# Token attention on one core: another order of the nine maxima units of a chunk

## The chip, the cores and the metric

One core of a Trainium2 chip runs the whole program in one launch. The metric is device time in microseconds, the median of the runs shown; lower is better. Engines are named as in the profile: PE is TensorE's matmuls and PEld its weight loads, DVE is VectorE, ACT is ScalarE, POOL is GpSimd, SP issues most of the DMAs.

## What is computed

The program holds a convolution layer with neighbourhood attention, then a layer over 2 x 2304 tokens, that is token attention followed by a gated mixture of eight experts. The change lies in the token attention:

```python
q, k, v = shape(h @ wq), shape(h @ wk), shape(h @ wv)     # 2 images, 8 heads, 2304 tokens, 48 wide
scores = jnp.einsum('bhqd,bhkd->bhqk', q, k)
scores = scores + compute_bias(rel_bias, S, S)            # depends on k - q alone
attn = jax.nn.softmax(scores, axis=-1)
out = jnp.einsum('bhqk,bhkd->bhqd', attn, v)
return out.transpose(...).reshape(B, S, 8 * 48) @ wo
```

The bias is a value per bucket of the distance between key and query. Beyond 27 tokens on either side it is constant, so only tiles of keys near the query's tile need more than one value: the near bias.

## The kernel before

There are 16 heads in all (2 images of 8). A head's 2304 queries are 6 chunks (`BANDS`) of 384 (`BAND`), a chunk is 3 tiles (`CT`) of 128 (`TILE`), and there are 18 key tiles (`KT`).

**Maxima.** The softmax needs a bound on each query's scores ahead of the exponentials. For that the scores are computed once with queries on the partitions, in single precision products of the rounded operands. A unit is one query tile against one group of six key tiles (`GROUPS` is 3), so a chunk has nine units and a head 54. `find_max` (L1264) computes a unit with two matmuls into the two banks of `a_m`; `read_max` (L1458) on DVE adds the near bias where it touches the unit (`near_parts` L1441, the additions at L1464), and reduces the 2 x 384 columns to 6 maxima (L1468). The buffer `a_m` holds one unit: PE waits for `max_read` of unit u before the matmuls of u + 1. Where the group holds the query tile itself there is an addition 128 columns wide; where it holds a neighbouring tile there is one 27 columns wide, or 54 if it holds both neighbours. So a unit has two, one or no additions. `join_max` (L1473) combines a chunk's maxima once all nine are read, and SP carries them through DRAM into a row of `a_q_lm`.

**Scores and weighing.** With keys on the partitions, the head's work is 54 slots (6 chunks of 9 pairs of key tiles). A slot's scores (`score`, L1278 and L1283) go to two of four banks of `a_s`; `add_near` (L1427, L1437) adds the near bias to up to two tiles of a slot; ACT takes the exponential (L1399); PE weighs the values with it (`weigh`, L1293).

**Order.** The slots are dealt into 30 sets (`SETS`), five per chunk: four of two slots and one of a single slot. All engines walk the same sets of a step, and a step handles head n together with the preparation of head m = n + 1. In a set PE runs, in this order: the second maxima of the set before, an output of the chunk before (in the third set of a chunk), a projection of the next head's queries or keys if `PROJ_SET` (L989) lists the set, the scores of the set's slots, the first maxima of the set, and the weighing of the slots of the set before. DVE runs: the second maxima's read, the division of the output, the split of the projection (`split_proj` L1481), the join, the near additions of the set's slots, the first maxima's read. Every engine runs its own list in order.

The maxima are ahead of the scores: the units of chunks 2 to 5 of head n are found in sets 0 to 19 of its own step, those of chunks 0 and 1 of the next head in sets 20 to 29. Chunk c's nine units fall on the nine slots of five sets, one each. Places 0, 2, 4, 6 and 8 of a chunk (the even ones) are the first maxima of their sets, found after the scores; places 1, 3, 5 and 7 are the second ones, found at the start of the next set. `max_unit(u)` (L1013) says which query tile and group stand at place u: before, group after group, and within a group the three query tiles.

A projection's three matmuls (L1260) go to the one bank `misc`, from which ACT takes the rounded part and DVE the remainder; `projected_for` says how many projections a unit needs. The twelve projections come in the order `PROJ`. In step 0 there is no head to score, and projections and maxima of head 0 stand alone.

Of the kernel before, what the change touches and what calls it, by code (L numbers as in the profile page):

```python
# [26 lines left out]
BANDS = SIDE // BROWS  # L27
# [23 lines left out]
KT = TOK // TILE  # L51
CT = BAND // TILE
# [930 lines left out]
GROUPS = KT // (2 * CT)  # L983
# [2 lines left out]
PROJ = [(1, 0), (1, 1), (0, 0), (1, 2), (1, 3), (1, 4), (1, 5), (0, 1), (0, 2), (0, 3), (0, 4), (0, 5)]  # L986
SETS = [range(PAIRS * c + j, PAIRS * c + min(j + 2, PAIRS)) for c in range(BANDS) for j in range(0, PAIRS, 2)]
SPC = len(SETS) // BANDS
PROJ_SET = [15, 16, 18, 19, 20, 21, 23, 24, 25, 26, 28, 29]  # L989
FIRST_MAX = 4 * PAIRS  # L990
QK_SET = 4
KEEP, OUT = 0, 2
# [17 lines left out]
NEAR = [(c, kt) for c in range(BANDS) for kt in range(KT) if near_cols(kt, c)]  # L1010


def max_unit(u):  # L1013

    c, rest = divmod(u, CT * GROUPS)
    group, r = divmod(rest, CT)
    return CT * c + r, group


def spot(kt):  # L1020
# [5 lines left out]
def projected_for(u):  # L1026

    qt, group = max_unit(u)
    return 1 + max(PROJ.index((0, qt // CT)), PROJ.index((1, 2 * group)), PROJ.index((1, 2 * group + 1)))
# [24 lines left out]
def attention_stage(env, x_hi, x_lo, tok, v_store, bias_store, max_store, w_head, w_o, w_f, loaded, expert_w):  # L1054
# [5 lines left out]
    with ExitStack() as ctx:  # L1060
# [62 lines left out]
        def weighs(n):  # L1123

            return n is not None and not (isinstance(n, int) and n == N)
# [5 lines left out]
        def chunk_before(n, c):  # L1131

            return (n, c - 1) if c else (n - 1, BANDS - 1)
# [29 lines left out]
        def join_at(n, m, a, g):  # L1163

            if g % PAIRS:
                return None
            c = (g - FIRST_MAX) // PAIRS - 1
            if c < 0:
                return (n, a, BANDS + c) if weighs(n) else None
            return (m, 1 - a, c) if m is not None else None  # L1170
# [83 lines left out]
        def _(pe):  # L1254
# [9 lines left out]
            def find_max(m, b, u):  # L1264
                qt, group = max_unit(u)
                for k in range(2):
                    mm = pe.matmul(m_ps[:, k, 0:BAND], q_hh[b][rows(k), tile(qt)], every_other(k_hl[b], k, group),  # L1267
                                   start=True, stop=True)
                mm.then_inc(s["max"], 1)
# [27 lines left out]
            def output(n, a, c):  # L1297

                pe.wait_ge(s["kept"], BANDS * n + c + 1)
                for k in range(CT):  # L1300
                    mm = pe.matmul(misc[:, 0, k * ZC:(k + 1) * ZC], o_f[:, tile(k)], wo_f[a][:, :], start=True, stop=True)
                mm.then_inc(s["z"], 1)

            def step(n, m, m_next, a):
# [27 lines left out]
                for i in sets(n):  # L1332
# [3 lines left out]
                    if j == OUT and has_before(n, c):  # L1336
# [4 lines left out]
                        output(pn, a if c else b, pc)  # L1341
                    if m is not None and i in PROJ_SET:
                        p = PROJ_SET.index(i)
                        if p == 0:
# [20 lines left out]
        def _(act):  # L1365
# [12 lines left out]
            def project(m, b, i):  # L1378
                which, c = PROJ[i]
                act.wait_ge(s["proj"], 2 * BANDS * m + i + 1)  # L1380
                if which:
                    act.activation(k_hl[b][:, chunk(c)], misc_cols(), ACT.Identity,
                                   bias=cst[:, C_ONE:C_ONE + 1]).then_inc(s["proj_hi"], 1)
                else:
                    act.activation(q_hh[b][:, chunk(c)], misc_cols(), ACT.Copy).then_inc(s["proj_hi"], 1)
# [18 lines left out]
            def step(n, m, m_next, a):  # L1404
# [3 lines left out]
                for i in sets(n):  # L1408
                    c, j = divmod(i, SPC)
                    if m is not None and i in PROJ_SET:  # L1410
                        project(m, b, PROJ_SET.index(i))
                    if weighs(n):
# [12 lines left out]
        def _(dve):  # L1425
# [15 lines left out]
            def near_parts(u):  # L1441

                qt, group = max_unit(u)
                parts = []
                here, bank, at = spot(qt)
                if here == group:
                    parts.append((bank, at * TILE, 0, TILE))
                before = qt > 0 and spot(qt - 1)[0] == group
                after = qt < KT - 1 and spot(qt + 1)[0] == group
                if before or after:  # L1450
                    bank, at = spot(qt - 1)[1:] if before else spot(qt + 1)[1:]
                    first = (at + 1) * TILE - REACH if before else at * TILE
                    parts.append((bank, first, TILE if before else TILE + REACH, REACH * (before + after)))
                return parts
# [26 lines left out]
            def split_proj(m, b, i):  # L1481
                which, c = PROJ[i]
                dve.wait_ge(s["proj_hi"], 2 * BANDS * m + i + 1)
                if which:
                    tiles = lambda buf: buf.rearrange("p (t x) -> p t x", x=TILE)
                    for part in range(2):

                        low = rows(1 - part)
                        mine = slice((CT * c + part) % 2, CT, 2)
                        to = tiles(k_hl[b][low, chunk(c)])[:, mine, :]  # L1490
                        ins = dve.tensor_tensor(to, tiles(misc[low, 0, 0:BAND])[:, mine, :], to.bitcast(F32), ALU.subtract)
                else:
                    ins = dve.tensor_tensor(q_lm[b][:, chunk(c)], misc_cols(), q_hh[b][:, chunk(c)].bitcast(F32),
                                            ALU.subtract)
                ins.then_inc(s["proj_lo"], 1)

            def divide(n, c):

                dve.wait_ge(s["z"], BANDS * n + c + 1)
                z = misc[:, 0, 0:CT * ZC].rearrange("p (k z) -> p k z", z=ZC)  # L1500
                dve.reciprocal(recip[:, :], z[:, :, P]).then_inc(s["recip"], 1)
                dve.wait_ge(s["recip"], BANDS * n + c + 1)
                if c or not isinstance(n, int) or n:
                    dve.wait_ge(s["added"], BANDS * n + c)
                dve.tensor_tensor(head_out[:, c % 2, :, :], z[:, :, 0:P],  # L1505
                                  recip[:, :].unsqueeze(2).to_broadcast([P, CT, P]), ALU.mult).then_inc(s["out"], 1)
# [5 lines left out]
            def step(n, m, m_next, a):  # L1512
# [11 lines left out]
                for i in sets(n):  # L1524
# [3 lines left out]
                    if j == OUT and has_before(n, c):  # L1528
                        divide(*chunk_before(n, c))
                    if m is not None and i in PROJ_SET:  # L1530
                        split_proj(m, b, PROJ_SET.index(i))
                    join = join_at(n, m, a, SETS[i][0])
# [397 lines left out]
```

## Time and profile before

| | us |
|---|---|
| median of 3 runs | 3256.55 (3253.17 to 3260.98) |
| the profiled execution | 3255.91 |
| its span in the trace | 3254.1 |
| token attention, about | 780 to 2614 of the span |

The profiled execution is one run; the time around its span is 1.8 us. Busy shares of an engine over the whole span are means over stages with different limits, so the attention is read from windows and from the timeline of one head.

### The profile page before, as it was taken

The numbers are of one execution on the slowest core, as the hardware profiler recorded it, in microseconds if no ns is written. First come the engines' busy times: TensorE is split into PE (matmuls) and PEld (weight loads), VectorE is DVE, ScalarE is ACT, GpSimd is POOL, SyncE is SP. The second block draws the span as 40 slices with busy tenths as digits, with TensorE's granted clock in tenths as the row PEclk, the third lists the DMA queues.
The fourth block names the chain that finished last, engine by engine and source line by source line (L and its number), as shares of the span: only waits on it lengthen the run. The fifth ranks groups of instructions, "written<-read, shape, count | busy, mean of one in ns | idle before, by whom it ended". The sixth has DMA issues, their size and how long they took to land. (4 is left out here: it accounts for less than half of the span.)

```text
span 3254.1 us, 53073 instructions
## 1 busy us (share of the span) xinstructions
PE 2854.6 (88%) x16684; PEld 1969.0 (61%) x16684; DVE 2019.6 (62%) x3853; ACT 1478.4 (45%) x2421; POOL 278.6 (9%) x332
## 2 busy tenths in 40 slices
PE   6678949885999999999999999999999986999999
PEld 5667848763455545545545555554555466888888
DVE  4413423324677767767777766776777657777777
ACT  2333324322444444444444544444444445555555
POOL 0000000111000000000000000000000002111111
PEclk9855965686999999999999999999999977999999
DMA  2251054014000000000000000000000000000000
GB/s 77 61 81 24 30 96 59 8 49 168 11 13 3 13 11 11 5 11 13 3 11 13 11 5 11 13 3 11 13 4 8 1 1 1 6 5 5 5 5 5
DMA packets 112844, 71.69 MB, mean 22 GB/s; under 512 B 80128, under 2 KB 106560, under 8 KB 111848
## 3 DMA queue, kind: packets, MB, share of 16 engines
q1 hardware_dynamic: 110056, 59.14, 8.2%
q0 software_dynamic: 2304, 9.44, 2.2%
q8 instruction: 125, 2.05, 0.4%
q14 instruction: 71, 0.58, 0.1%
q10 hardware_dynamic: 288, 0.48, 0.0%
HBM read 47.67 MB, written 21.36 MB: 21 GB/s over the span
## 5 line engine op out<-in xcount | busy, mean ns | idle before, releaser
L1399 ACT ACTIVATE a_p<-a_s,a_bias_s 128x768 f32<-128x768 f32 (+1 forms) x912 | 743.9, 864 | 716.4 <-PE a_s L1283 475.7
L1468 DVE TENSOR_REDUCE a_tm<-a_m 128x6 f32<-128x768 f32 x864 | 826.5, 957 | 234.4 <-PE a_m L1267 220.8
L1293 PE MATMUL a_o<-a_p,a_v 128*64 128x384 f32 x3456 | 666.5, 502 | 0.3 <-ACT a_p L1399 0.3
L1267 PE MATMUL a_m<-a_k_hl,a_q_hh 64*128 64x384 f32 x1728 | 348.9, 400 | 126.0 <-DVE a_tm L1468 109.0
L1278 PE MATMUL a_s<-a_q_hh,a_k_hl 128*128 128x384 f32 x1728 | 414.2, 357 | 7.9 <-issue 6.7
L1267 PEld LDWEIGHTS a_m<-a_k_hl,a_q_hh 64*128 64x128 f32 x1728 | 164.6, 187 | 404.7 <-DVE a_tm L1468 394.6
L1293 PEld LDWEIGHTS a_o<-a_p,a_v 128*64 128x64 f32 x3456 | 205.9, 136 | 253.3 <-issue 242.1
L1278 PEld LDWEIGHTS a_s<-a_q_hh,a_k_hl 128*128 128x128 f32 x1728 | 290.6, 189 | 72.5 <-issue 58.5
L1283 PE MATMUL a_s<-a_q_lm,a_k_hl 64*128 64x384 f32 x1728 | 281.9, 395 | 0.0
L1248 POOL TENSOR_TENSOR tok<-tok,a_ho 128x384 f32<-128x384 f32 x96 | 96.5, 1005 | 1786.2 <-DVE a_ho L1505 1786.2
L1778 DVE SCALAR_TENSOR_TENSOR e_wf<-e_g_ps,e_b,e_wf 128x384 f32<-128x384 f32 x288 | 177.8, 617 | 112.8 <-ACT e_wf L1738 86.4
L1738 ACT ACTIVATE e_wf<-e_h_ps 128x384 f32<-128x384 f32 x288 | 141.8, 492 | 224.6 <-PE e_h_ps L1700 224.6
L519 PE MATMUL n_sc<-n_q,n_k 104*128 104x60 f32 (+3 forms) x768 | 152.9, 374 | 89.5 <-DMA n_k<-qk_store 86.6
L1464 DVE TENSOR_TENSOR a_m<-a_m,a_bias_m 128x128 f32<-128x128 f32 (+2 forms) x640 | 130.1, 244 | 138.5 <-PE a_m L1267 133.9
L1784 DVE TENSOR_TENSOR e_alo<-e_wf,e_ahi 128x384 fp32r<-128x384 f32 x288 | 213.2, 740 | 0.0
L519 PEld LDWEIGHTS n_sc<-n_q,n_k 104*128 104x128 f32 x768 | 152.8, 301 | 94.4 <-DMA n_k<-qk_store 88.1
L1283 PEld LDWEIGHTS a_s<-a_q_lm,a_k_hl 64*128 64x128 f32 x1728 | 133.3, 186 | 121.1 <-issue 121.1
L1437 DVE SCALAR_TENSOR_TENSOR a_s<-a_bias_s,a_s 128x155 f32<-128x155 f32 (+2 forms) x448 | 136.8, 359 | 60.9 <-PE a_s L1283 60.4
L1745 ACT ACTIVATE e_ahi<-e_wf 128x384 fp32r<-128x384 f32 x288 | 148.7, 516 | 0.4 <-DVE e_wf L1778 0.4
L1823 POOL TENSOR_TENSOR t<-t,e_wf 128x384 f32 (+1 forms) x96 | 97.8, 1019 | 449.9 <-DVE e_wf L1792 449.9
L593 ACT ACTIVATE n_p<-n_sc,hscale 128x496 f32<-128x496 f32 x96 | 64.9, 676 | 153.6 <-PE n_sc L519 153.6
L612 DVE TENSOR_TENSOR n_olo<-n_ob,n_ohi 128x384 fp32r<-128x384 f32 x24 | 13.3, 556 | 189.8 <-ACT n_ohi L582 189.7
(231 smaller groups left out, 4241.6 us busy)
## 6 DMA issues: line engine op xcount, KB each, us to landing
n_q<-qk_store POOLq DMA_DIRECT2D x48, 192.0 KB, 14.0
n_k<-qk_store SPq DMA_DIRECT2D x48, 192.0 KB, 13.1
v_store<-v_sb SPq DMA_DIRECT2D x6, 1152.0 KB, 5.1
a_v<-v_store SPq DMA_DIRECT2D x16, 432.0 KB, 4.3
e_wf<-w SPq DMA_DIRECT2D x3, 1536.0 KB, 10.0
a_q_lm<-max_store SPq DMA_DIRECT2D x192, 1.5 KB
t<-x SPq DMA_DIRECT2D x2, 1152.0 KB, 7.2
qk_store<-c_k_hi SPq DMA_DIRECT2D x12, 192.0 KB, 1.9
```

What stands on the lines that cost most here:

```text
L519: mm = pe.matmul(dst, k_aug[:, s, tile * TILE:(tile + 1) * TILE], q[:, r:r + nr, col:col + ncol], start=True, stop=True)
L1267: mm = pe.matmul(m_ps[:, k, 0:BAND], q_hh[b][rows(k), tile(qt)], every_other(k_hl[b], k, group), start=True, stop=True)
L1278: pe.matmul(s_ps[:, 2 * (g % 2) + k, 0:BAND], k_hl[a][:, tile(2 * j + k)], q_hh[a][:, chunk(c)], start=True, stop=False)
L1283: mm = pe.matmul(s_ps[:, 2 * (g % 2) + k, 0:BAND], k_hl[a][rows(k), tile(2 * j + k)], q_lm[a][rows(k), chunk(c)], start=False, stop=True)
L1293: mm = pe.matmul(o_ps[k * HALF:(k + 1) * HALF, 0, 0:BAND], vh[a][:, 2 * j + k, :], probs[:, 2 * ring(a, g) + k, :], start=(j == 0), stop=( ...
L1399: ins = act.activation(probs[:, 2 * ring(a, g) + first:2 * ring(a, g) + last, :], s_ps[:, 2 * (g % 2) + first:2 * (g % 2) + last, 0:BAND], ...
L1437: dve.scalar_tensor_tensor(sc, bias_s[a][:, u0:u0 + near[1] - near[0]], bias_s[a][:, side:side + 1], sc, ALU.subtract, ALU.add).then_inc(s ...
L1468: dve.tensor_reduce(to, m_ps[:, :, 0:BAND].rearrange("p b (t x) -> p b t x", x=TILE), AX.X, ALU.max).then_inc(s["max_read"], 1)
L1738: act.activation(silu[:, i % 2, :], h_ps[:, i % 2, 0:BAND], ACT.Silu).then_inc(s["silu"], 1)
L1745: act.activation(a_hi[:, i % A_RING, :], a_f[:, i % A_RING, :], ACT.Copy).then_inc(s["hi"], 1)
L1778: dve.scalar_tensor_tensor(a_f[:, i % A_RING, :], g_ps[:, i % 2, 0:BAND], b3_sb[:, i:i + 1], silu[:, i % 2, :], ALU.add, ALU.mult).then_in ...
L1784: dve.tensor_tensor(a_lo[:, i % A_RING, :], a_f[:, i % A_RING, :], a_hi[:, i % A_RING, :].bitcast(F32), ALU.subtract).then_inc(s["lo"], 1)
```

## The change

`max_unit` now reads a table. For each chunk, `in_turn` sorts the nine units so that those that the near bias touches come first (by group), and deals them to the even places 0, 2, 4, 6, 8 and then to the odd ones 1, 3, 5, 7. Three or four units of a chunk are touched:

| chunk | touched places before | touched places after |
|---|---|---|
| 0 | 0, 1, 2 | 0, 2, 4 |
| 1 | 0, 1, 2, 5 | 0, 2, 4, 6 |
| 2 | 0, 3, 4, 5 | 0, 2, 4, 6 |
| 3 | 3, 4, 5, 8 | 0, 2, 4, 6 |
| 4 | 3, 6, 7, 8 | 0, 2, 4, 6 |
| 5 | 6, 7, 8 | 0, 2, 4 |

After the change the units with one addition stand at place 6 of chunk 1, 0 of chunk 2, 6 of chunk 3 and 0 of chunk 4; all other touched ones have two. Number and width of the additions are the same as before. Since units of the later groups come sooner in chunk 0, the projections move: the first six by one listed set, so that set 14 now has one and set 23 has none.

```diff
-PROJ_SET = [15, 16, 18, 19, 20, 21, 23, 24, 25, 26, 28, 29]
+PROJ_SET = [14, 15, 16, 18, 19, 20, 21, 24, 25, 26, 28, 29]
...
+def touched(qt, group):
+
+    return any(t // (2 * CT) == group for t in (qt - 1, qt, qt + 1) if 0 <= t < KT)
+
+
+def in_turn(c):
+
+    units = [(CT * c + r, group) for group in range(GROUPS) for r in range(CT)]
+    place = [None] * len(units)
+    spots = [*range(0, len(units), 2), *range(1, len(units), 2)]
+    for at, unit in zip(spots, sorted(units, key=lambda v: (not touched(*v), v[1]))):
+        place[at] = unit
+    return place
+
+
+TURNS = [unit for c in range(BANDS) for unit in in_turn(c)]
+
+
 def max_unit(u):
 
-    c, rest = divmod(u, CT * GROUPS)
-    group, r = divmod(rest, CT)
-    return CT * c + r, group
+    return TURNS[u]
```

## Rows read from the trace of the kernel before

**Rows 1.** The page: span, and the costliest groups (busy, mean ns | idle before).

```profile
span 3254.1 us, 53073 instructions
...
L1464 DVE TENSOR_TENSOR a_m<-a_m,a_bias_m 128x128 f32<-128x128 f32 (+2 forms) x640 | 130.1, 244 | 138.5 <-PE a_m L1267 133.9
```

**Rows 2.** Windows, attention's steady part: length, busy per engine, clock, DMA, GB/s.

```profile
850.00:2600.00 1750.00, 1636.74 (x9337) 892.10 (x9334) 1231.66 (x2513) 846.43 (x1157) 92.22 (x92) 1.00 0.06 9
```

**Rows 3.** Lines of PE, 850 to 2600 us: busy, mean ns | idle before.

```profile
L1278 PE MATMUL a_s<-a_q_hh,a_k_hl 128*128 128x384 f32 x1649 | 392.7, 355 | 6.7 <-issue 6.7
L1267 PE MATMUL a_m<-a_k_hl,a_q_hh 64*128 64x384 f32 x1650 | 327.5, 393 | 106.6 <-DVE a_tm L1468 90.7
```

**Rows 4.** Timeline, chunk 1, places 2 to 5: start, duration in us.

```profile
1501.11 0.34 PE L1267 MATMUL a_m<-a_k_hl,a_q_hh 64*128 64x384 f32 x2
...
1501.49 0.39 DVE L1464 TENSOR_TENSOR a_m<-a_m,a_bias_m 128x128 f32<-128x128 f32 x2 [0.26 <-PE a_m L1267]
...
1501.91 0.96 DVE L1468 TENSOR_REDUCE a_tm<-a_m 128x6 f32<-128x768 f32 x1
...
1502.93 0.44 PE L1267 MATMUL a_m<-a_k_hl,a_q_hh 64*128 64x384 f32 x2
...
1505.33 0.33 PE L1267 MATMUL a_m<-a_k_hl,a_q_hh 64*128 64x384 f32 x2
...
1507.04 0.44 PE L1267 MATMUL a_m<-a_k_hl,a_q_hh 64*128 64x384 f32 x2
```

**Rows 5.** Timeline, chunk 3 from place 2, and the matmul behind chunk 5's place 4.

```profile
1537.75 0.34 PE L1267 MATMUL a_m<-a_k_hl,a_q_hh 64*128 64x384 f32 x2
...
1537.78 0.96 DVE L1437 SCALAR_TENSOR_TENSOR a_s<-a_bias_s,a_s 128x283 f32<-128x283 f32 x3 [0.33 <-PE a_s L1283]
...
1538.64 0.95 DVE L1468 TENSOR_REDUCE a_tm<-a_m 128x6 f32<-128x768 f32 x1
...
1539.65 0.44 PE L1267 MATMUL a_m<-a_k_hl,a_q_hh 64*128 64x384 f32 x2
...
1580.86 0.44 PE L1267 MATMUL a_m<-a_k_hl,a_q_hh 64*128 64x384 f32 x2 [0.41 <-DVE a_tm L1468]
```

**Rows 6.** Timeline, chunk 4, the read at place 4 and the next maxima.

```profile
1560.19 0.95 DVE L1468 TENSOR_REDUCE a_tm<-a_m 128x6 f32<-128x768 f32 x1
...
1561.42 0.44 PE L1267 MATMUL a_m<-a_k_hl,a_q_hh 64*128 64x384 f32 x2
```

**Rows 7.** Timeline, chunk 2 from place 5 to 7, and chunk 4 places 1 and 2.

```profile
1525.93 0.44 PE L1267 MATMUL a_m<-a_k_hl,a_q_hh 64*128 64x384 f32 x2
...
1526.41 0.42 DVE L1464 TENSOR_TENSOR a_m<-a_m,a_bias_m 128x128 f32<-128x128 f32 x2 [0.54 <-PE a_m L1267]
...
1527.88 0.44 PE L1267 MATMUL a_m<-a_k_hl,a_q_hh 64*128 64x384 f32 x2
...
1529.69 0.44 PE L1267 MATMUL a_m<-a_k_hl,a_q_hh 64*128 64x384 f32 x2
...
1553.68 0.44 PE L1267 MATMUL a_m<-a_k_hl,a_q_hh 64*128 64x384 f32 x2 [0.26 <-DVE a_tm L1468]
...
1555.40 0.33 PE L1267 MATMUL a_m<-a_k_hl,a_q_hh 64*128 64x384 f32 x2
```

**Rows 8.** Timeline, chunk 0 places 5 to 8, and chunk 4 places 7 and 8.

```profile
1487.03 0.44 PE L1267 MATMUL a_m<-a_k_hl,a_q_hh 64*128 64x384 f32 x2
...
1489.28 0.34 PE L1267 MATMUL a_m<-a_k_hl,a_q_hh 64*128 64x384 f32 x2
...
1491.63 0.44 PE L1267 MATMUL a_m<-a_k_hl,a_q_hh 64*128 64x384 f32 x2 [0.57 <-DVE a_tm L1468]
...
1493.36 0.34 PE L1267 MATMUL a_m<-a_k_hl,a_q_hh 64*128 64x384 f32 x2
...
1564.96 0.45 PE L1267 MATMUL a_m<-a_k_hl,a_q_hh 64*128 64x384 f32 x2
...
1566.91 0.44 PE L1267 MATMUL a_m<-a_k_hl,a_q_hh 64*128 64x384 f32 x2 [0.59 <-DVE a_tm L1468]
```

## Prediction

> **What bounds the kernel now.** I read the page first. The span is 3254.1 us [rows 1], and the profiled execution took 3255.91 us, 0.64 under the median of the runs shown (3256.55). Then I asked for busy time by stretch. The token attention covers some 1,830 us; its steady part, 1,750 us, has TensorE busy for 1,636.7 us, VectorE for 1,231.7 and ScalarE for 846.4 [rows 2]. TensorE sets the pace there and still stands idle for 113 us. The view by lines of that stretch says for whom: 106.6 us stand ahead of the maxima matmul L1267, nearly all of it released by VectorE's read of the unit before (L1468). The score matmuls wait 6.7 us, none of it for an exponential [rows 3]. So a head takes what TensorE's work takes plus the waits at L1267, about 7 us per head, and the change can act only through these.
>
> The two banks of `a_m` hold one unit, so maxima matmul u+1 starts only after read u. What hides read u is TensorE's work between the two. Behind a first maxima (even place) that is the weighing of the slots of the previous set, four matmul pairs, or two at place 0. Behind a second maxima (odd place) it is the scores of the next set, with an output or a projection ahead of them in some sets. I therefore went through the timeline of one steady head (1476 to 1591 us) place by place, and took each interval from one maxima matmul to the next. A place is named by chunk and place, c3p2.
>
> **What a touched unit costs at an even place.** VectorE works in its program's order: near additions of the scores (L1437), then the unit's own additions (L1464), then the reduction. Three cases.
>
> Prompt: VectorE is free when the unit's matmul ends. An untouched unit has the interval 1505.33 to 1507.04 = 1.71 us; a touched one 1501.11 to 1502.93 = 1.82 [rows 4]. The two additions put the reduction off by 0.42 (1501.49 to 1501.91), of which 0.31 falls into the weighing and 0.11 shows. With 54 columns instead of 27 in the second addition the pair is busy 0.42 rather than 0.39 [rows 7], so I take 0.45 and 0.14 there.
>
> Backlogged: the set has three or four near additions, and they start only when the scores are there (at c3p2 after 0.33 us of waiting for L1283). The untouched read at c3p2 so starts at 1538.64, 0.89 after its matmul began, ends at 1539.59, and the next maxima matmul starts 0.06 later, its own interval already 1.90 [rows 5]. No cover is left, and a pair costs its full 0.42 or 0.45. Another such place is c5p4, where TensorE already waits 0.41 [rows 5].
>
> Place 0: only one slot is weighed, and even an untouched prompt read leaves a wait of 0.26 (c4p0) [rows 7]; additions cost in full there too.
>
> Now the places. These turn from untouched to touched. In full: c3p0, c3p2, c5p0 (54 columns) and c4p2, c5p4 (27 columns): 3 x 0.45 + 2 x 0.42 = 2.19. c4p0 has one addition of 27 columns: 0.22, half a pair, the mean of one addition being 244 ns [rows 1]. c4p4 stands behind two near additions; its read ends at 1561.14 and the next matmul starts 0.28 later, 0.22 of that cover [rows 6]: 0.45 - 0.22 = 0.23. Prompt: c2p2 at 0.11, c5p2 at 0.14; c2p6, whose interval is 1.81 already because its matmul started late [rows 7], about 0.04. Together 2.93 us in chunks 2 to 5. In chunks 0 and 1: c0p4 0.14, c1p4 0.11, and c1p6 with one addition behind two near ones, between nothing and 0.22, taken as 0.10: 0.35 us. At c0p0, c0p2, c1p0, c1p2, c2p0, c2p4, c3p4 and c4p6 touched stays touched, nothing changes. At place 8 the weighing of two slots and the scores of a whole set cover any read.
>
> **What the odd places give back.** Where a projection or an output lies in the gap, a touched odd read was hidden already (c0p1, c1p1, c1p5, c2p3, c3p3, c4p3): no gain. Where only scores lie there, the interval was 1.95 (c2p5, 1525.93 to 1527.88) and is 1.72 with an untouched unit (c4p1, 1553.68 to 1555.40) [rows 7]: 0.23 each at c2p5 and c3p5. A matmul that no longer starts late saves a further 0.10 in its own interval (1.81 against 1.71 [rows 4, 7]): c3p6, c4p8, c5p8. c4p7 had 1.95 (1564.96 to 1566.91, 0.59 of it waiting) and gets the projection of set 14 in the gap as well; c0p7, untouched and with a projection, shows 1.73 (1491.63 to 1493.36) [rows 8]: 0.22. c5p7 is the same with a projection on both sides, 0.22. c5p6 turns untouched: 0.11. Chunks 2 to 5 together: 0.46 + 0.30 + 0.44 + 0.11 = 1.31 us.
>
> **The moved projection.** Set 23 loses one. Interval c0p5, with it, is 2.25 (1487.03 to 1489.28); without it 1.72 [rows 7, 8]: 0.53 gained. VectorE's split of it no longer holds up the four near additions of c0p6, whose wait of 0.57 [rows 8] should fall to the 0.41 of the other place with four [rows 5]: 0.16. Set 14 takes one, hidden at c4p7 as above. The order of kinds shifts by one place in sets 15 to 21, of equal matmul time, so I cost that at nothing; TensorE's matmuls hide it, and without that cover it is the 0.1 or so by which the two splits differ.
>
> **The sum.** Chunks 0 and 1: 0.35 - 0.69 = -0.34 us, in the 15 heads whose units of these chunks are found under another head's scores: -5 us. Chunks 2 to 5: 2.93 - 1.31 = +1.62 us in 16 heads: +26 us. Ahead of head 0 five projections instead of four stand alone before set 20: between nothing and a little over one interval with a projection (2.25 [rows 8]), taken as 2 us. In all +23 us: 3255.9 + 22.8 = 3278.7 for the profiled execution, 3279 beside the median. Bounds: 0.1 either way on each of some four unsure places (c1p6, c0p6, c5p2, c4p4) is 6 us.
>
> The Trainium skill (VectorE: DVE Perf Modes, section on the TRN2 errata) prices an fp32 two-tensor operation at 151 fixed cycles and one per element at 0.96 GHz; as an estimate that makes a pair 0.48 to 0.51 us where the rows have 0.42 to 0.45, and the sum would be some 7 us higher by it, 3286.
>
> **Rivals.** *Dearer additions.* If the two additions of a backlogged read do not overlap, a pair costs 2 x 0.244 = 0.49 [rows 1], and 0.05 more at some ten places is 0.5 us a head: 3287. Against it, both pairs seen step by 0.42 to 0.45. Chance 0.09.
>
> *Given back (the other side).* Place: the five backlogged places. A longer wait of TensorE there gives ScalarE time, so the scores of the next set might start without a wait that they would otherwise have. If all 2.19 us came back, the time would be 3279 - 16 x 2.19 = 3244; it turns faster once more than 1.4 of the 2.19 is returned. Against it, the scores do not wait for exponentials now (0.0 of 6.7 us [rows 3]), so there is nothing to return. Chance 0.08.
>
> *A mere exchange.* The waits move from odd to even places and their sum stays near 7 us per head: the change does not do what it says, 3257. That needs the five to cost under half of a pair, 0.2, or near additions that start earlier because VectorE is free earlier. Against it, at c3p2 they wait for scores, not for VectorE [rows 5], and the odd place ahead of it was untouched before as well. Chance 0.10.
>
> *The clock falls.* The stretch ran at the granted clock 1.00, the upper level of 2.4 GHz, with 106.6 us of short waits in it [rows 2, 3]. If longer waits took it to 1.2 GHz for a hundredth of the 1,636.7 us of matmul work, that would add 16 us more: 3295. Waits of the new length (up to about 1 us) would have to do what those before do not. Chance 0.02. The Trainium skill (TensorE: Matmul & The Clock Gate, section on the second failure mode) says that frequent short idles between groups of matmuls can make the clock alternate between the two levels; by that rule such a loss could come, and this trace does not show it.
>
> **Numbers.** The forecast, 3279 with its own range of 3271 to 3287, gets 0.71, the dearer additions 0.09, the clock 0.02, the exchange 0.10, the given-back 0.08. A measurement of this kernel can tell about 0.2%, 6.5 us, from no change. Faster by more than that has 0.08, the given-back case. The exchange is within it mostly, 0.10. Slower has 0.82. The range reaches down towards the exchange and up past the dearer case: 3262 to 3290.
>
> **What would show it.** The waits of L1267 for L1468 in the steady part should grow although TensorE's work stays. At c3p0, c3p2, c4p2, c5p0 and c5p4 the wait should be near 0.98, 0.57, 0.57, 1.03 and 0.83; at c2p5, c3p5, c4p7 and c5p7 it should vanish. A head should last about 1.3 us longer. The near additions should start as long after the scores as before. I am wrong if the waits at the five stay as they were, if the scores' own waits were what set the interval, or if the odd places shorten by more than the 0.23 seen.

## The result and the profile after

The change made the kernel slower: 3280.75 us (3277.30 to 3283.47, 4 runs) against 3255.23 us before, a ratio of 1.0075 with a 95% interval of 1.0057 to 1.0093. The forecast was 3279. The profiled execution took 3283.47 us, its span 3281.6.

The lines of the changed kernel stand 16 further down: L1283 is the maxima matmul, L1299 the scores' second part, L1453 the near additions, L1480 the units' own additions, L1484 the reduction; in covered_places and covered_2 they stand 14 further still (L1297, L1313, L1467, L1494, L1498). First the view by lines of PE in the changed kernel, 850 to 2600 us (busy us, mean ns | idle before).

```profile
L1294 PE MATMUL a_s<-a_q_hh,a_k_hl 128*128 128x384 f32 x1624 | 387.7, 356 | 7.6 <-issue 7.6
L1283 PE MATMUL a_m<-a_k_hl,a_q_hh 64*128 64x384 f32 x1624 | 316.5, 386 | 136.2 <-DVE a_tm L1484 121.8
```

Beside [rows 3] the scores wait as little as before, and the maxima matmuls wait 136.2 us where it was 106.6, though this window now holds 1624 of them instead of 1650. Per unit (two matmuls) that is 0.168 against 0.129 us, per head of 54 units 9.1 against 7.0. That is 2.1 us more, while most heads last only 1.3 to 1.5 us longer: the maxima matmuls are recorded shorter at the same time (386 ns against 393, some 0.8 us for the 108 of a head), mainly at c2p6, c3p6, c4p8 and c5p8, where they no longer start late.

Where it comes from shows in the timeline of one steady head, the one shown before. Chunk 3, places 0 and 2 (start, duration in us):

```profile
1547.39 0.34 PE L1283 MATMUL a_m<-a_k_hl,a_q_hh 64*128 64x384 f32 x2
...
1548.05 0.41 DVE L1480 TENSOR_TENSOR a_m<-a_m,a_bias_m 128x128 f32<-128x128 f32 x2
1548.49 0.96 DVE L1484 TENSOR_REDUCE a_tm<-a_m 128x6 f32<-128x768 f32 x1
...
1549.51 0.45 PE L1283 MATMUL a_m<-a_k_hl,a_q_hh 64*128 64x384 f32 x2 [0.98 <-DVE a_tm L1484]
...
1551.23 0.34 PE L1283 MATMUL a_m<-a_k_hl,a_q_hh 64*128 64x384 f32 x2
1551.26 0.96 DVE L1453 SCALAR_TENSOR_TENSOR a_s<-a_bias_s,a_s 128x283 f32<-128x283 f32 x3 [0.31 <-PE a_s L1299]
...
1552.12 0.42 DVE L1480 TENSOR_TENSOR a_m<-a_m,a_bias_m 128x128 f32<-128x128 f32 x2
1552.57 0.96 DVE L1484 TENSOR_REDUCE a_tm<-a_m 128x6 f32<-128x768 f32 x1
...
1553.59 0.44 PE L1283 MATMUL a_m<-a_k_hl,a_q_hh 64*128 64x384 f32 x2 [0.58 <-DVE a_tm L1484]
```

This is the place of [rows 5] again. The near additions still wait for the scores (0.31 us, 0.33 before) and take 0.96; behind them come, new, the unit's own two additions, and the reduction starts 1.34 us after the matmul instead of 0.89. TensorE waits 0.58 at the end; the prediction had 0.57, and 0.98 at c3p0.

The matmuls that end the other waits of chunks 4 and 5, in the view of PE alone: behind c4p0, c4p2, c4p4, c5p0 and c5p4.

```profile
1567.52 0.44 PE L1283 MATMUL a_m<-a_k_hl,a_q_hh 64*128 64x384 f32 x2 [0.49 <-DVE a_tm L1484]
...
1571.59 0.45 PE L1283 MATMUL a_m<-a_k_hl,a_q_hh 64*128 64x384 f32 x2 [0.56 <-DVE a_tm L1484]
...
1575.94 0.44 PE L1283 MATMUL a_m<-a_k_hl,a_q_hh 64*128 64x384 f32 x2 [0.16 <-DVE a_tm L1484]
...
1586.99 0.45 PE L1283 MATMUL a_m<-a_k_hl,a_q_hh 64*128 64x384 f32 x2 [1.04 <-DVE a_tm L1484]
...
1596.10 0.45 PE L1283 MATMUL a_m<-a_k_hl,a_q_hh 64*128 64x384 f32 x2 [0.84 <-DVE a_tm L1484]
```

And the gains, in the same timeline: c0p5 and c0p6, c2p5, c4p7.

```profile
1500.52 0.44 PE L1283 MATMUL a_m<-a_k_hl,a_q_hh 64*128 64x384 f32 x2
...
1502.24 0.34 PE L1283 MATMUL a_m<-a_k_hl,a_q_hh 64*128 64x384 f32 x2
...
1504.43 0.45 PE L1283 MATMUL a_m<-a_k_hl,a_q_hh 64*128 64x384 f32 x2 [0.41 <-DVE a_tm L1484]
...
1539.16 0.45 PE L1283 MATMUL a_m<-a_k_hl,a_q_hh 64*128 64x384 f32 x2
...
1540.89 0.34 PE L1283 MATMUL a_m<-a_k_hl,a_q_hh 64*128 64x384 f32 x2
...
1579.51 0.45 PE L1283 MATMUL a_m<-a_k_hl,a_q_hh 64*128 64x384 f32 x2
...
1581.23 0.34 PE L1283 MATMUL a_m<-a_k_hl,a_q_hh 64*128 64x384 f32 x2
```

The interval at c0p5 is 1.72 (2.25 before), at c0p6 2.19 (2.35) with the wait at 0.41, at c2p5 1.73 (1.95) and at c4p7 1.72 (1.95) [rows 7, 8]; the wait of 0.59 at c4p7 is gone.

All places at once, worked out from the starts of the maxima matmuls as the median over heads 2 to 13 (us, after less before, beside what the prediction had):

| place | predicted | measured | place | predicted | measured |
|---|---|---|---|---|---|
| c3p0 | +0.45 | +0.46 | c0p5 | -0.53 | -0.54 |
| c3p2 | +0.45 | +0.45 | c0p6 | -0.16 | -0.17 |
| c4p2 | +0.42 | +0.42 | c2p5 | -0.23 | -0.23 |
| c5p0 | +0.45 | +0.45 | c3p5 | -0.23 | -0.19 |
| c5p4 | +0.42 | +0.43 | c4p7 | -0.22 | -0.23 |
| c4p0 | +0.22 | +0.23 | c5p7 | -0.22 | -0.23 |
| c4p4 | +0.23 | +0.23 | c5p6 | -0.11 | -0.14 |
| c5p2 | +0.14 | +0.14 | c3p6 | -0.10 | -0.11 |
| c0p4 | +0.14 | +0.14 | c4p8 | -0.10 | -0.10 |
| c2p2 | +0.11 | +0.11 | c5p8 | -0.10 | -0.10 |
| c1p4 | +0.11 | +0.11 | c1p2 | 0 | +0.03 |
| c1p6 | +0.10 | +0.18 | c4p6 | 0 | +0.03 |
| c2p6 | +0.04 | +0.03 | c3p4 | 0 | -0.03 |

No other place moved by more than 0.02. Most heads last 1.3 to 1.5 us longer; heads 3, 5 and 11 became longer by 3.1, 1.9 and 3.3 us (the last section shows what is seen there).

### The profile page after: what moved, and what is told of

It reads as the page before. It is cut to its first block and busy times, and to the rows that moved or that the text cites. A ratio compares the mean times of both kernels' runs of the same rounds, so it can differ in the third digit from the quotient of the medians.

```text
span 3281.6 us, 53073 instructions
## 1 busy us (share of the span) xinstructions
PE 2843.4 (87%) x16684; PEld 1964.0 (60%) x16684; DVE 2019.4 (62%) x3853; ACT 1478.4 (45%) x2421; POOL 278.3 (8%) x332
## 5 line engine op out<-in xcount | busy, mean ns | idle before, releaser
L1484 DVE TENSOR_REDUCE a_tm<-a_m 128x6 f32<-128x768 f32 x864 | 827.1, 957 | 250.9 <-PE a_m L1283 238.6
L1283 PE MATMUL a_m<-a_k_hl,a_q_hh 64*128 64x384 f32 x1728 | 342.9, 393 | 160.1 <-DVE a_tm L1484 144.8
L1294 PE MATMUL a_s<-a_q_hh,a_k_hl 128*128 128x384 f32 x1728 | 415.7, 358 | 8.9 <-issue 7.6
L1283 PEld LDWEIGHTS a_m<-a_k_hl,a_q_hh 64*128 64x128 f32 x1728 | 165.2, 187 | 426.3 <-DVE a_tm L1484 407.6
L1294 PEld LDWEIGHTS a_s<-a_q_hh,a_k_hl 128*128 128x128 f32 x1728 | 291.6, 190 | 73.7 <-issue 60.1
L1299 PE MATMUL a_s<-a_q_lm,a_k_hl 64*128 64x384 f32 x1728 | 282.5, 396 | 0.0
L1299 PEld LDWEIGHTS a_s<-a_q_lm,a_k_hl 64*128 64x128 f32 x1728 | 133.7, 186 | 121.6 <-issue 121.6
L1480 DVE TENSOR_TENSOR a_m<-a_m,a_bias_m 128x128 f32<-128x128 f32 (+2 forms) x640 | 129.6, 244 | 116.1 <-PE a_m L1283 113.6
L1453 DVE SCALAR_TENSOR_TENSOR a_s<-a_bias_s,a_s 128x155 f32<-128x155 f32 (+2 forms) x448 | 136.8, 360 | 70.2 <-PE a_s L1299 70.2
```

Of the source, the lines that this page charges most:

```text
L1294: pe.matmul(s_ps[:, 2 * (g % 2) + k, 0:BAND], k_hl[a][:, tile(2 * j + k)], q_hh[a][:, chunk(c)], start=True, stop=False)
L1299: mm = pe.matmul(s_ps[:, 2 * (g % 2) + k, 0:BAND], k_hl[a][rows(k), tile(2 * j + k)], q_lm[a][rows(k), chunk(c)], start=False, stop=True)
L1453: dve.scalar_tensor_tensor(sc, bias_s[a][:, u0:u0 + near[1] - near[0]], bias_s[a][:, side:side + 1], sc, ALU.subtract, ALU.add).then_inc(s ...
L1484: dve.tensor_reduce(to, m_ps[:, :, 0:BAND].rearrange("p b (t x) -> p b t x", x=TILE), AX.X, ALU.max).then_inc(s["max_read"], 1)
```

## The experiments

The theory: a read's additions cost what its own gap does not cover; at the backlogged even places and at place 0 that is all of them, and the moved projection pays a part back. Rivals: the moved projection is what costs; the lost time is given back at the scores; alternate dealing costs as such.

**order_alone.** Chunk 0 in the old order, and the old sets of the projections.

```diff
-PROJ_SET = [14, 15, 16, 18, 19, 20, 21, 24, 25, 26, 28, 29]
+PROJ_SET = [15, 16, 18, 19, 20, 21, 23, 24, 25, 26, 28, 29]
-TURNS = [unit for c in range(BANDS) for unit in in_turn(c)]
+TURNS = [unit for c in range(BANDS) for unit in (in_turn(c) if c else by_group(c))]
```

> The new order in chunks 1 to 5 alone; chunk 0 and the listed sets of the projections as before. Theory (each place pays by its own cover): per head chunk 1 pays 0.31 us, chunks 2 to 5 pay 1.5 us, where c4p7 now is untouched without a projection (1.95 to 1.50 us) and c0p5 and c0p6 keep 2.25 and 2.35: 16 x 1.5 + 15 x 0.31 = 29 us over before, near 3284 us, a little slower than the full change. Rival, that the moved projections are what cost time: within 5 us of before, near 3256.

Measured 3285.53 us against 3257.38 before on its chip, ratio 1.0087 (1.0070 to 1.0103). The intervals at c3p0, c3p2, c4p2, c5p0 and c5p4 grow by the same 0.42 to 0.46, and c4p7 falls from 1.95 to 1.49. The order alone carries the loss.

**projections_alone.** The kernel before, with the other line of the change.

```diff
-PROJ_SET = [15, 16, 18, 19, 20, 21, 23, 24, 25, 26, 28, 29]
+PROJ_SET = [14, 15, 16, 18, 19, 20, 21, 24, 25, 26, 28, 29]
```

> The order of before with the projections' sets of the change. Theory: c0p5 falls from 2.25 to 1.72 us, c0p6 from 2.35 to 2.19, and c4p7, still touched, stays at 1.95 with the projection hidden in it; 15 x 0.70 = 10.5 us saved, some 3 us lost ahead of head 0: near 3248 us, faster than before by 0.2%. Rival, that the moved projections cost: slower than before by up to 25 us, 3280.

Measured 3243.88 us, ratio 0.9957 (0.9944 to 0.9971): faster, by 13.5 us where some 9 were expected. Only two places move: c0p6 by -0.17 and c0p5, whose matmuls in the timeline are

```profile
1479.08 0.44 PE L1267 MATMUL a_m<-a_k_hl,a_q_hh 64*128 64x384 f32 x2
1480.80 0.34 PE L1267 MATMUL a_m<-a_k_hl,a_q_hh 64*128 64x384 f32 x2
```

1.72 us apart, 2.25 before [rows 8]. The intervals make 0.7 us a head, 10.5 in 15 heads. Ahead of head 0 the first scores come 2.0 us later, where 3 were expected. Some 3.5 us beyond the places lie in heads 3 and 5, which are 2.3 and 2.5 us shorter in the profiled execution: behind the turns of the loop the granted clock was 1.00 there and 0.72 in the kernel before (last section). The attention also began 3.1 us earlier in it. So the places account for some 8.5 of the 13.5 us. The rival that the projections cost is refuted.

**odd_places.** The deal turned round.

```diff
-    spots = [*range(0, len(units), 2), *range(1, len(units), 2)]
+    spots = [*range(1, len(units), 2), *range(0, len(units), 2)]
```

> The change with the deal turned round: touched units at places 1, 3, 5, 7, untouched ones at the even places. Theory: all costs of the even places go (3.7 us per head in chunks 2 to 5, 1.6 in chunks 0 and 1), and places 1, 5 and 7 without enough cover pay 0.2 to 0.5 us each (2.3 and 0.3 us per head): 40 us under the change, near 3240 us, faster than before. Rival, that dealing touched units alternately costs as such, on whichever side: near 3280.

Measured 3236.25 us, ratio 0.9934 (0.9920 to 0.9948). The same units dealt in the same alternate way to the other side make the kernel faster than the change by 0.0141 in the ratios, some 46 us. It pays where predicted: c2p7 +0.46, c3p1, c3p7 and c4p5 +0.23 over before. Two untouched places grew as well: c2p2 by 0.11, as its matmul now starts late behind the touched c2p1 (the 0.10 that the prediction has for a late start), and c5p4 by 0.18, which no term had and covered_2 comes back to. So dealing alternately costs nothing as such; the side does.

**covered_places.** Each touched unit at a place that the intervals show covered, and where those run out at an even place with little to pay.

```diff
-TURNS = [unit for c in range(BANDS) for unit in in_turn(c)]
+COVERED = [{1: (0, 0), 3: (1, 0), 8: (2, 0)},
+           {8: (3, 0), 3: (4, 0), 1: (5, 0), 5: (5, 1)},
+           {2: (6, 0), 4: (6, 1), 3: (7, 1), 8: (8, 1)},
+           {3: (9, 1), 8: (10, 1), 4: (11, 1), 6: (11, 2)},
+           {4: (12, 1), 6: (12, 2), 3: (13, 2), 8: (14, 2)},
+           {3: (15, 2), 1: (16, 2), 8: (17, 2)}]
...
+TURNS = [unit for c in range(BANDS) for unit in in_covered(c)]
```

> The change with each touched unit put where the intervals show cover: place 8 and place 3 in every chunk, places 1 and 5 where a projection lies in the gap, and for the rest the prompt even places with the narrower additions. Theory: against the change 1.6 us per head less in chunks 0 and 1 (15 heads) and 3.3 us less in chunks 2 to 5 (16 heads), 77 us in all: near 3203 us. Rival, that time saved at the maxima comes back as waits of the scores for exponentials: half of it or less, 3240 or over, with those waits seen at the scores' line.

Measured 3206.09 us, ratio 0.9843 (0.9829 to 0.9856): faster than both kernels, 1.6% under before, 3 us from the sum made of the intervals. The time saved stayed saved: in 850 to 2550 us the score matmuls wait 7.2 us, none of it for an exponential. One place came out dearer than the sum had it: c5p4, whose unit is untouched here, takes 2.36 us where it took 2.19 in the kernel before.

**five_bare.** Keeps the change's order and leaves out the near bias of five units.

```diff
+            BARE = [9 * c + p for c, p in ((3, 0), (3, 2), (4, 2), (5, 0), (5, 4))]
...
-                return parts
+                return parts if u not in BARE else []
```

> The change, with the near bias left out of the maxima of the five units at c3p0, c3p2, c4p2, c5p0 and c5p4 (a part of the computation is left out: ten additions of VectorE per head). Theory: at these places nothing covers the additions, so their whole 2.2 us per head leaves the path: 16 x 2.2 = 35 us under the change, near 3246 us. Rival, that time lost there is partly given back later in the set: 15 us or less, 3266 or over.

Measured 3248.05 us against 3254.78, ratio 0.9977 (0.9966 to 0.9987). Against the change, by the ratios, that is 0.0098, 32 us, of the 35 that the five units were charged. Their intervals fall by 0.42 to 0.46 each; at c3p2 the matmuls are now

```profile
1535.48 0.33 PE L1283 MATMUL a_m<-a_k_hl,a_q_hh 64*128 64x384 f32 x2
...
1537.38 0.44 PE L1283 MATMUL a_m<-a_k_hl,a_q_hh 64*128 64x384 f32 x2
```

1.90 us apart, as in the kernel before [rows 5]. No other place moved by more than 0.02 against the change, so hardly any of that time had been given back elsewhere.

**reads_first.** The change, with the reads of the first maxima ahead of the near additions in VectorE's list.

```diff
+                    maxima(SETS[i][0])
                     if weighs(n):
                         if i == 0:
                             dve.wait_ge(bs_in[a], 16 * (half(n) + 1))
                         for g in SETS[i]:
                             add_near(n, a, g)
-                    maxima(SETS[i][0])
```

> The change, with VectorE's list altered: the first maxima of a set are read ahead of the near additions of its scores, instead of behind them. Theory: the backlog at the even places goes (c3p2, c4p2, c5p4, c0p6, c2p0 fall to the intervals of prompt reads, 3.6 us per head), but the near additions start about 1.4 us later, the exponentials with them, and the scores of the next set then wait for ScalarE, 1 to 2 us in each of some ten sets with near additions: slower than the change, 3300 to 3450 us, with a new wait of the scores' line for exponentials. Rival, that the exponentials have that much room: the 3.6 us are kept, 3225.

Measured 3367.12 us, ratio 1.0348 (1.0331 to 1.0365). The backlog goes as expected (c3p2 1.84, c4p2 1.82, c5p4 1.82, c2p0 1.62), and a new wait stands at the scores. The line of the scores, 850 to 2700 us, and the scores behind c4p5:

```profile
L1294 PE MATMUL a_s<-a_q_hh,a_k_hl 128*128 128x384 f32 x1649 | 426.7, 364 | 79.6 <-ACT a_p L1415 75.5 <-issue 2.6
```

```profile
1607.24 0.62 PE L1294 MATMUL a_s<-a_q_hh,a_k_hl 128*128 128x384 f32 x2 [0.94 <-ACT a_p L1415]
1608.04 0.61 PE L1294 MATMUL a_s<-a_q_hh,a_k_hl 128*128 128x384 f32 x2 [0.18 <-ACT a_p L1415]
```

None of the scores' wait was for an exponential before [rows 3]; here 75.5 us are. The near additions come first for good reason, and the backlog at the even places is the price of that order.

**covered_2.** Against covered_places, the touched unit at c4p4 goes to c4p1, and chunk 5's touched places are 1, 5 and 8 instead of 1, 3 and 8.

```diff
-           {4: (12, 1), 6: (12, 2), 3: (13, 2), 8: (14, 2)},
-           {3: (15, 2), 1: (16, 2), 8: (17, 2)}]
+           {1: (12, 1), 6: (12, 2), 3: (13, 2), 8: (14, 2)},
+           {1: (15, 2), 5: (16, 2), 8: (17, 2)}]
```

> The run covered_places with two units moved: chunk 5's from place 3 to place 5 and chunk 4's one-addition unit from place 4 to place 1. In covered_places c5p4 took 2.365 us against 2.186 before and c4p4 1.87 against 1.71. Theory: a touched read at place 3 puts off the division and with it the near additions of the next set, so place 3 is not free ahead of a backlogged place 4; moved away, c5p4 is 2.19 again and c4p4 1.71, c4p1 stays at 1.72: 16 x 0.34 = 5 us less, near 3201. Rival, that the division has nothing to do with it: unchanged, 3206.

Measured 3203.06 us, ratio 0.9836 (0.9820 to 0.9853). The times do not tell it from covered_places, as the intervals overlap; the places do. The set of c5p4, first in covered_places, then in covered_2:

```profile
1557.73 0.56 DVE L1535 TENSOR_TENSOR a_ho<-a_x,a_rec 128x384 f32<-128x384 f32 x1 [0.15 <-DVE a_rec L1531]
1557.99 0.34 PE L1297 MATMUL a_m<-a_k_hl,a_q_hh 64*128 64x384 f32 x2
1558.21 1.23 DVE L1467 SCALAR_TENSOR_TENSOR a_s<-a_bias_s,a_s 128x27 f32<-128x27 f32 x4
...
1560.35 0.44 PE L1297 MATMUL a_m<-a_k_hl,a_q_hh 64*128 64x384 f32 x2 [0.58 <-DVE a_tm L1498]
```

```profile
1560.82 0.56 DVE L1535 TENSOR_TENSOR a_ho<-a_x,a_rec 128x384 f32<-128x384 f32 x1 [0.15 <-DVE a_rec L1531]
...
1561.52 0.34 PE L1297 MATMUL a_m<-a_k_hl,a_q_hh 64*128 64x384 f32 x2
1561.55 1.24 DVE L1467 SCALAR_TENSOR_TENSOR a_s<-a_bias_s,a_s 128x27 f32<-128x27 f32 x4 [0.18 <-PE a_s L1313]
...
1563.71 0.44 PE L1297 MATMUL a_m<-a_k_hl,a_q_hh 64*128 64x384 f32 x2 [0.41 <-DVE a_tm L1498]
```

With a touched unit at place 3 the division of the output ends 0.30 us after the maxima matmul has begun, and the near additions start behind it at 0.22, without waiting for scores; with place 3 untouched the division is over, they wait 0.18 for the scores and start at 0.03. That is the 0.17 us between the waits of 0.58 and 0.41. So place 3 is free only where the next place is not backlogged. At c4p4 0.17 were saved too, but c4p5 behind it grew by 0.10, from 1.73 to 1.82. Here a part came back: with c4p4 read sooner the next scores start sooner, but place 3 of chunk 4 is still touched, so the division and with it the near additions and the exponential are as late as before. The exponential ends at 1545.29, 0.40 after those scores began (0.21 in covered_places), and the weights of their second pair wait for it:

```profile
1543.59 1.70 ACT L1429 ACTIVATE a_p<-a_s,a_bias_s 128x768 f32<-128x768 f32 x2 [3.10 <-DVE a_s L1467]
...
1545.34 0.30 PEld L1308 LDWEIGHTS a_s<-a_q_hh,a_k_hl 128*128 128x128 f32 x2 [0.15 <-ACT a_p L1429]
```

The four first score matmuls last 1.07 us there against 0.97 in covered_places. All told this version has the lowest median, 1.6% under the kernel before.

## Why the prediction came out as it did

The bound and the mechanism held. The scores' matmuls kept their length (L1294 has a mean of 356 ns, 355 before [rows 3]), the waits at the maxima grew from 7.0 to 9.1 us per head, and the five backlogged places paid their full pair of additions (c3p0, c3p2, c4p2, c5p0 and c5p4 ended at waits of 0.98, 0.58, 0.56, 1.04 and 0.84, against 0.98, 0.57, 0.57, 1.03 and 0.83). five_bare shows it by taking those additions away.

The price of a pair held: the dearer rival's 0.49 does not agree with the rows after, where the reduction starts 0.44 and 0.45 us behind the additions with 54 columns (1548.05 to 1548.49, 1552.12 to 1552.57) and 0.42 with 27 (c5p4, 1594.66 to 1595.08). The estimate from the Trainium skill (VectorE: DVE Perf Modes, section on the TRN2 errata), 0.48 to 0.50 us by its figures where the prediction has 0.51, does not agree with these rows either. The given-back rival fell with five_bare, the mere exchange with the time itself and with the near additions at c3p2, which wait for the scores as before.

Terms that were mis-sized. c1p6 was taken as 0.10 between bounds of nothing and 0.22 and measured 0.18. The timeline of before shows why: one addition puts a read off by 0.23 (1507.52 to 1507.75, at c1p5), and the read at c1p6 had only 0.05 us of cover left, as it ends at 1510.89 and the next maxima matmul starts at 1511.00, 0.06 of which is the step from a read to a matmul. Three places that were costed at nothing because touched stays touched moved by 0.03: the second addition is now 54 columns wide instead of 27 at c1p2 and c4p6, and 27 instead of 54 at c3p4. The widths also account for c3p5, which had 27 columns and an interval of 1.92 and gave back 0.19 instead of 0.23, and for c5p6, which had 54 and gave back 0.14 instead of 0.11. Ahead of head 0 the first maxima matmul starts 14.75 us behind the first projection where it was 12.0, and the first scores 3.1 us later, against the 2 us taken.

The places so come to about 1.4 us per head instead of 1.3 (1.66 in chunks 2 to 5, less 0.24 in chunks 0 and 1), and with the 3.1 us ahead of head 0 to some 26 us. Another 4 us of the profiled difference lie where the sum had no term, in heads 3, 5 and 11, and some 2 us were gained behind the attention (638.9 us from the last maxima matmul to the end, 641.1 before); these two have nothing to do with the argument and partly cancel by luck. So the sum was short: the profiled difference is 27.6 us and that of the medians 25.5, against 22.8.

"A projection or an output in the gap hides a touched odd read" held for TensorE's interval, but covered_places and covered_2 showed its limit: behind place 3 the read puts off the division and with it the near additions of the next set. The change itself did not show this, as none of its odd units is touched; odd_places did, at c5p4.

The clock rival, which had 0.02, was placed at the maxima waits, on the condition that waits of up to about 1 us do what shorter ones had not done. Longer ones were there before: behind c2p0 TensorE waits some 1.3 us in most heads of both kernels, and from head 1 on at most 1.36. No fall of the clock was found behind the maxima waits of the change; around this one the granted clock was 1.00 (1644 to 1654 us).

```profile
1646.97 0.44 PE L1283 MATMUL a_m<-a_k_hl,a_q_hh 64*128 64x384 f32 x2 [1.35 <-DVE a_tm L1484]
```

The clock did fall elsewhere, at turns of the loop, in the kernel before too; the 1.00 of [rows 2] is a mean over 1,750 us that does not show it.

## What to carry to other kernels

Where an engine's list is in order, the cover of a step is not the length of the other engine's work alone but what is left of it behind everything queued ahead of the step; so measure it place by place, as the interval from one release to the next, before dealing heavier work to "first" or "second" places. The same additions made the kernel 25 us slower in the places of this change and 50 us faster in the covered ones, of which the small companion edit, the moved projection, is some 8.5 us by its places (13.5 measured by itself). Try the parts of a change apart even if the whole is slower.

## What was not expected of the hardware

At the turns of the loop that runs two heads a pass, ahead of heads 3, 5 and 11 (counted from 0), TensorE stood idle in both kernels without anything to wait for that the profile shows, and the clock fell behind most of these turns. In the changed kernel at head 3, first the view of PE, then the windows (the clock is the third figure from the end):

```profile
1173.44 1.64 PE L1294 MATMUL a_s<-a_q_hh,a_k_hl 128*128 128x384 f32 x4 [2.71 <-issue]
```

```profile
1170.00:1180.00 10.00, 6.98 (x26) 3.74 (x22) 4.76 (x11) 3.10 (x5) 0.00 (x0) 0.65 0.04 5
1406.00:1416.00 10.00, 6.72 (x30) 3.24 (x28) 5.55 (x13) 3.12 (x5) 0.00 (x0) 0.79 0.04 5
2104.00:2114.00 10.00, 7.36 (x30) 3.91 (x28) 4.92 (x12) 3.13 (x5) 0.00 (x0) 0.71 0.04 5
```

After the idle 2.71 us four score matmuls take 1.64 us where 0.96 is usual, and the mean clock of 0.65 says that the lower level, 1.2 GHz, was granted for much of the stretch. The same three turns before show idle times of 2.2, 2.3 and 2.2 us and clocks of 0.72, 0.72 and 1.00 in windows placed alike. That heads 3, 5 and 11 grew by more than their places explain, head 11 most, where the kernel before had kept its clock, fits it.

The other runs speak against the change as the cause, as the fall comes and goes at the same turns. In projections_alone idles of 2.2 to 2.4 us left the clock at 1.00 at all three. In order_alone idles of 2.1 us at heads 3 and 5 left it at 1.00, and 2.46 us at head 11 was followed by 0.72. Nor does the length of the idle decide: five_bare had the longest of all runs, 2.76 us at head 3, and a clock of 1.00 around it, and 2.20 us at head 5 with 0.73.

```profile
1167.68 0.96 PE L1294 MATMUL a_s<-a_q_hh,a_k_hl 128*128 128x384 f32 x4 [2.76 <-issue]
```

```profile
1165.00:1175.00 10.00, 6.00 (x34) 3.11 (x34) 5.30 (x13) 3.97 (x6) 0.00 (x0) 1.00 0.03 3
1394.00:1404.00 10.00, 7.23 (x32) 3.80 (x28) 4.89 (x12) 3.38 (x6) 0.00 (x0) 0.73 0.04 5
```

What decides it stays open. Each kernel was profiled once, and the changed kernel's own runs spread over 6 us.

In reads_first the clock fell without such a turn: there were waits of 0.49 and 1.20 us in a row, and the granted clock of the 10 us from 1068 on was 0.83.

```profile
1068.06 0.44 PE L1283 MATMUL a_m<-a_k_hl,a_q_hh 64*128 64x384 f32 x2 [0.49 <-DVE a_tm L1484]
1069.70 0.61 PE L1294 MATMUL a_s<-a_q_hh,a_k_hl 128*128 128x384 f32 x2 [1.20 <-ACT a_p L1415]
```

```profile
1068.00:1078.00 10.00, 8.55 (x42) 4.50 (x44) 5.46 (x14) 4.53 (x6) 0.78 (x1) 0.83 0.27 46
```

The rule of the Trainium skill (TensorE: Matmul & The Clock Gate, section on the second failure mode), that frequent short idles between groups of matmuls can make the clock alternate between its two levels, agrees with this row. In the change itself, with single waits of up to 1.36 us, no such fall was seen away from the turns of the loop.
